# One result table for both mixtures of experts, with a wait between neighbouring additions only where the expert changes

**Profiler page.** One profiled execution on the slowest core, in us unless ns is written; L12 is line 12 of the kernel. 1 busy time (PEld: TensorE's weight loads), 2 busy tenths in 40 slices (PEclk: granted clock), 3 DMA queues, 4 the chain that ended last, 5 costly groups with the idle time before them and its releaser, 6 DMA issues.

```text
span 1547.1 us, 29960 instructions
## 1 busy us (share of the span) xinstructions
PE 1275.5 (82%) x8722; PEld 1044.8 (68%) x8723; DVE 924.8 (60%) x2309; ACT 727.7 (47%) x1870; POOL 774.5 (50%) x623
## 2 busy tenths in 40 slices
PE   2729999997268999999998999998738199999995
PEld 2718888886146777677776777676538178777774
DVE  6464444443338777878777777877565844444442
ACT  3433333333137666666667657666424233333331
POOL 7615777775014543544453444344357146666664
PEclk9999999998669999999999999999965599999998
DMA  8573444444371617070524425150045424434343
GB/s 284 162 235 60 73 75 76 72 76 77 103 157 56 137 36 156 9 157 24 135 55 109 81 79 111 54 109 2 0 146 187 122 54 64 67 62 67 64 66 45
DMA packets 103713, 143.20 MB, mean 93 GB/s; under 512 B 17520, under 2 KB 69360, under 8 KB 103664
## 3 DMA queue, kind: packets, MB, share of 16 engines
q1 hardware_dynamic: 71408, 87.46, 22.8%
q0 software_dynamic: 27648, 38.36, 15.5%
q10 hardware_dynamic: 4608, 16.78, 3.5%
HBM read 76.62 MB, written 65.94 MB: 92 GB/s over the span
## 4 chain that ended last, share of the span: by engine, by line
PE 63%; DVE 16%; ACT 7%; issue 6%; DMA 5%; POOL 2%; SPq 0%; ACTq 0%; POOLq 0%; DVEq 0%; PEldq 0%
PE psum L73 15%; PE psum L75 12%; PE psum L74 12%; PE psum L1293 6%; ACT p_rows L1100 5%; DVE negmax L1189 5%; PE psum L656 4%; PE psum L1305 3%; PE psum L1234 3%; PE psum L583 3%; PE psum L650 2%; PE psum L576 2%; PE psum L1242 2%; DVE p_rows L1124 1%; DMA out_rows<-y,ids 1%
## 5 line engine op out<-in xcount | busy, mean ns | idle before, releaser
L1124 POOL TENSOR_SCALAR p_rows<-p_rows,factor 128x128 f32<-128x128 f32 (+3 forms) x256 | 273.8, 1089 | 400.3 <-DVE factor L1198 400.3
L1100 ACT ACTIVATE p_rows<-psum,negmax 128x512 f32<-128x512 f32 (+3 forms) x512 | 263.7, 534 | 134.8 <-DVE negmax L1189 134.8
L680 ACT ACTIVATE h<-psum 128x512 f32<-128x512 f32 x144 | 86.1, 598 | 351.8 <-PE psum L75 351.8
L1189 DVE TENSOR_REDUCE negmax<-psum 128x1 f32<-128x512 f32 (+3 forms) x512 | 209.2, 479 | 52.6 <-PE psum L1242 52.6
L408 POOL DMA_INDIRECT xg<-moe_xf,ids x144 | 142.1, 987 | 123.4 <-DVE ids L562 67.5
L706 DVE TENSOR_TENSOR xt_lo<-psum,xt_hi 128x256 fp32r<-128x256 f32 x144 | 61.1, 425 | 222.1 <-ACT xt_hi L684 222.1
L1293 PE MATMUL psum<-ident,p_rows 128*128 128x128 f32 x1280 | 165.1, 277 | 26.3 <-ACT p_rows L1100 23.2
L1293 PEld LDWEIGHTS psum<-ident,p_rows 128*128 128x128 f32 x1280 | 146.1, 142 | 43.1 <-ACT p_rows L1100 22.6
L73 PE MATMUL psum<-w_hi,ht_lo 128*128 x576 | 173.6, 301 | 0.3
L421 POOL DMA_INDIRECT out_rows<-y,ids x72 | 114.2, 1586 | 97.8 <-DMA out_rows<-y,ids 92.7
L74 PE MATMUL psum<-w_lo,ht_hi 128*128 x576 | 160.7, 279 | 0.0
(11 more groups left out here) (163 smaller groups left out, 2802.1 us busy)
## 6 DMA issues: line engine op xcount, KB each, us to landing
staged<-in_w ACTq DMA_DIRECT2D x32, 512.0 KB, 3.7
q_rows<-q_rows_d SPq DMA_DIRECT2D x64, 192.0 KB, 8.1
k_rows<-k_rows_d SPq DMA_DIRECT2D x64, 192.0 KB, 8.7
moe_xf<-xf SPq DMA_DIRECT2D x16, 512.0 KB, 4.2
q_rows_d<-xn_or_qk SPq DMA_DIRECT2D x24, 256.0 KB
k_rows_d<-xn_or_qk SPq DMA_DIRECT2D x24, 256.0 KB
x_rows<-in_x SPq DMA_DIRECT2D x4, 1024.0 KB, 14.3
x_after_first<-x_rows SPq DMA_DIRECT2D x4, 1024.0 KB, 8.8
```

The source lines that it names most:

```text
L680: act.activation(m.h[p][:], hb[p][:], ACT.Gelu).then_inc(self.gelu_done, 1)
L1100: last = act.activation(m.rows_of(h)[:, IN_ROWS[i]:IN_ROWS[i] + (i + 1) * P], s[:, AT_QUERY[i]:AT_QUERY[i] + (i + 1) * P], ACT.Exp, bias=m ...
L1124: last = eng.tensor_scalar(m.rows_of(h)[:, cut], m.rows_of(h)[:, cut], m.factor[h % 2][:, i:i + 1], None, ALU.mult)
L1189: dve.tensor_reduce(m.negmax[:, i, h % GH:h % GH + 1], s[:, AT_QUERY[i]:AT_QUERY[i] + (i + 1) * P], AX.X, ALU.max, negate=True).then_inc(s ...
```

**Starting point.**

| what | before |
|---|---|
| time, median of 3 | 1549.23 us |
| profiled execution: its time, its span | 1548.85 us, 1547.1 us |
| TensorE, VectorE, ScalarE, GpSimd busy | 82%, 60%, 47%, 50% of the span |
| first mixture, 200 to 378 us: TensorE, GpSimd busy | 174.30 and 124.94 of 178 us |
| second mixture, 1250 to 1515 us: TensorE, GpSimd busy | 247.18 and 166.63 of 265 us |
| attention, 445 to 1125 us: TensorE, GpSimd busy | 627.21 and 297.56 of 680 us |
| shares of the chain that ended last | TensorE 63%, VectorE 16%, ScalarE 7%, issue 6%, DMA 5%, GpSimd 2% |

**Computes.**

```python
x = x + 0.5 * ffn(layernorm(x))    # 8 experts, each row goes to its best 2
x = x + attention(layernorm(x))    # 16 heads, 512 x 512 scores per head, causal
x = x + 0.5 * ffn(layernorm(x))

def ffn(x):
    rn = layernorm(x) * ln_gamma + ln_beta
    probs = softmax(rn @ gate_w.T)
    rw, sel = top_k(probs, 2)
    comb = sum(one_hot(sel, 8) * rw[..., None], axis=1)
    h = gelu(einsum('nc,efc->enf', x, w1))
    y = einsum('enf,ecf->enc', h, w2)
    return einsum('enc,ne->nc', y, comb)
```

**Modification.** Both mixtures now use one table. The first addition waits for the table to be filled, additions 1 and 2 wait for their predecessor, and each later addition waits for the landing count of the other parity that stands in a small table, `landed`. GpSimd reads that count from SBUF into a register. For slot j the count is that of addition j-1 where slot j has another expert than slot j-1, and that of addition j-3 where it has the same one. VectorE works the table out with two further operations while it routes, and GpSimd fills it first with an iota. The second table of the first mixture goes, with its zeroing, and so do the second load of each attention batch (`x_odd`) and GpSimd's sum of the two (`whole`); VectorE's moments wait for the load itself.

```diff
@@ -384,6 +387,8 @@
                 pool.tensor_tensor(w[1][:, cut], m.staged[n % STAGED][:], w[0][:, cut].bitcast(F32), ALU.subtract)\
                     .then_inc(self.lo_done, 1)
 
+        pool.iota(m.landed[:], pattern=[[16, NS // 2], [0, 2]], base=16, channel_multiplier=0)\
+            .then_inc(self.landed_counted, 1)
         done = 0
         for q in range(c.QUARTERS):
             low_parts(range(done, self.EARLY[q]))
@@ -413,8 +418,12 @@
 
             if j == 0:
                 pool.wait_ge(self.sum_started, self.starts)
+            elif len(self.sums) == 1 and j < 3:
+                pool.wait_ge(self.added[1 - j % 2], 16 * ((j - 1) // 2 + 1))
             elif len(self.sums) == 1:
-                pool.wait_ge(self.added[1 - j % 2], 16 * ((j - 1) // 2 + 1))
+                landed = pool.value_load(m.landed[0:1, j - 1:j], min_val=16, max_val=16 * (NS // 2))
+                pool.wait_ge(self.added[1 - j % 2], landed)
+                pool.sem_inc(c.waited, 1)
             elif j > 1:
                 pool.wait_ge(self.added[j % 2], 16 * (j // 2))
             pool.wait_ge(self.y_ready, j + 1)
@@ -538,6 +547,11 @@
         do(dve.tensor_tensor(m.past[:], c.slot_iota[:, 0:NS].unsqueeze(2).to_broadcast(ne),
                              m.endt[:].unsqueeze(1).to_broadcast(ne), ALU.is_ge))
         do(dve.tensor_reduce(m.wsel[:], m.past[:], AX.X, ALU.add))
+        do(dve.scalar_tensor_tensor(out=m.same[:, 0:NS - 1], in0=m.wsel[:, 0:NS - 1], scalar=float(E - 1),
+                                    in1=m.wsel[:, 1:NS], op0=ALU.min, op1=ALU.is_equal))
+        dve.wait_ge(self.landed_counted, 1)
+        do(dve.scalar_tensor_tensor(out=m.landed[:, 0:NS - 1], in0=m.same[:, 0:NS - 1], scalar=-16.0,
+                                    in1=m.landed[:, 0:NS - 1], op0=ALU.mult, op1=ALU.add))
         do(dve.tensor_scalar(m.woff[:], m.wsel[:], float(E - 1), float(WE), ALU.min, ALU.mult))
         do(dve.tensor_scalar(m.wsel[:], m.wsel[:], float(E - 1), float(-E), ALU.min, ALU.add))
         do(dve.tensor_tensor(m.expert_of[:], c.e_iota[:].unsqueeze(1).to_broadcast(ne),
@@ -763,7 +777,6 @@
     at_start, at_end = {}, {}
     if not last:
         at_start[0] = [("load", 1)]
-        at_end[0] = [("whole", 1)]
         at_end[1] = [("moments", 1)]
         at_end[2] = [("norm", 1)]
         places[3] = [("turn_x", 1, 0), ("turn_x", 1, 1), ("qk", 1, 0, 0)]
@@ -985,14 +995,7 @@
 
         def walk(b, order):
             for _, (kind, *a) in numbered(order):
-                if kind == "whole":
-                    pool.wait_ge(self.x_in, 16 * (b + 2))
-                    pool.sem_inc(self.c.waited, 1)
-                    pool.wait_ge(self.x_odd_in, 16 * (b + 2))
-                    pool.sem_inc(self.c.waited, 1)
-                    rows = self.c.x[:, bass.ds(TB * b + TB, TB), :]
-                    pool.tensor_tensor(rows, rows, m.x_odd[:], ALU.add).then_inc(self.x_whole, 1)
-                elif kind == "moments":
+                if kind == "moments":
                     pool.wait_ge(self.var_ready, b + 2)
                     pool.tensor_tensor(m.rstd[:], m.var[:], self.c.minus_half[:, 0:TB], ALU.pow)\
                         .then_inc(self.rstd_ready, 1)
@@ -1048,15 +1051,8 @@
         def walk(b, order):
             for n, (kind, *a) in numbered(order):
                 if kind == "load":
-                    if not isinstance(b, int) or b >= 0:
-                        sp.wait_ge(self.x_in, 16 * (b + 1))
-                        sp.sem_inc(self.c.waited, 1)
-                        sp.wait_ge(self.x_whole, b + 1)
-                        sp.sem_inc(self.c.waited, 1)
-                    even, odd = [d[bass.ds(TB * P * b + TB * P, TB * P), :].rearrange("(t p) c -> p t c", p=P)
-                                 for d in self.x_d]
-                    sp.dma_start(self.c.x[:, bass.ds(TB * b + TB, TB), :], even).then_inc(self.x_in, 16)
-                    sp.dma_start(m.x_odd[:], odd).then_inc(self.x_odd_in, 16)
+                    rows = self.x_d[0][bass.ds(TB * P * b + TB * P, TB * P), :].rearrange("(t p) c -> p t c", p=P)
+                    sp.dma_start(self.c.x[:, bass.ds(TB * b + TB, TB), :], rows).then_inc(self.x_in, 16)
                 elif kind == "qk":
                     _, w, t = a
                     if w == 0 and t == 0 and (not isinstance(b, int) or b >= 0):
@@ -1154,7 +1150,7 @@
                 if kind == "weights":
                     self.dve_weights(dve, range(W_CHUNKS))
                 elif kind == "moments":
-                    dve.wait_ge(self.x_whole, b + 2)
+                    dve.wait_ge(self.x_in, 16 * (b + 2))
                     dve.sem_inc(self.c.waited, 1)
                     for i in range(TB):
                         dve.bn_stats(m.stats[:, i, :], row(b, TB + i)).then_inc(self.stats_done, 1)
@@ -1356,7 +1352,7 @@
             moe_memory = MoeMemory(nc, scope)
         with ExitStack() as scope:
             attention_memory = AttentionMemory(nc, scope)
-        first = Moe(core, moe_memory, "moe1", [nc.dram_tensor(f"x_after_first{i}", [ROWS, C], F32, kind="Internal") for i in range(2)])
+        first = Moe(core, moe_memory, "moe1", [nc.dram_tensor(f"x_after_first{i}", [ROWS, C], F32, kind="Internal") for i in range(1)])
         attention = Attention(core, attention_memory, first)
         second = Moe(core, moe_memory, "moe2", [out])
         block = ctx.enter_context(nc.Block())
```

More of the change, by code:

```diff
@@ L189, in __init__ @@
         self.ids = sb("ids", [P, NS], I32)
+        self.landed = sb("landed", [P, NS], I32)
         self.expert_of = sb("expert_of", [P, NS, E], F32)
@@ L225, in __init__ @@
             self.past = sb("past", [P, NS, E], BF16)
+            self.same = sb("same", [P, NS], F32)
             self.wsel = sb("wsel", [P, NS], F32)
@@ L285, in __init__ @@
         self.ids_ready = sem("ids_ready")
+        self.landed_counted = sem("landed_counted")
         self.gathered = [sem(f"gathered{i}") for i in range(XG)]
@@ L797, in before_batches @@
 def before_batches():
-    return [("load", 1), ("weights", 0), ("whole", 1), ("moments", 1), ("norm", 1), *[("turn_x", 1, k) for k in range(KC)],
+    return [("load", 1), ("weights", 0), ("moments", 1), ("norm", 1), *[("turn_x", 1, k) for k in range(KC)],
             *[("qk", 1, w, t) for w in range(2) for t in range(2)], *[("v", 1, i, 0) for i in range(TB - 1)]]
@@ L859, in __init__ @@
         self.mv = sb("a_mv", [P, 2, TB], F32)
-        self.x_odd = sb("x_odd", [P, TB, C], F32)
         self.var = sb("a_var", [P, TB], F32)
@@ L904, in __init__ @@
         self.x_in = sem("x_in")
-        self.x_odd_in = sem("x_odd_in")
-        self.x_whole = sem("x_whole")
         self.stats_done = sem("stats_done")
```

**Outcome.** The kernel now needs 1.8% less time.

The changed kernel takes 1521.41 us (median of 4 runs, 1519.5 to 1523.24) beside 1549.55 us for the kernel before: a ratio of 0.9819, 95% interval 0.9800 to 0.9837, or 28.1 us less. Its profiled execution has a span of 1521.2 us, 25.9 us under that of before.

A forecast was written before the change was run, and what follows sets the result against it. The prediction took TensorE to bound the first mixture and the chain of additions waiting on landings the second; -35 + 4 - 5 + 1 = -35 us gave 1514 us, range 1501 to 1546.

The forecast's parts named there:

- The main cause: Second mixture's additions: without the landing wait, except at about 7 expert changes, 4.09 us a slot becomes about 3.6; 35 us won.
- TensorE's pace in the first mixture: First mixture before: TensorE busy 98% of the time sets 3.55 us a slot, the pace the second might reach.
- The register read: GpSimd's added read and wait in both mixtures: mostly hidden or absorbed, about 3.6 us a slot; 4 us lost in first.
- The feared case: Read not overlapped, GpSimd's loop about 3.95 us: first mixture loses 28 us, second wins 10; about 1563 us; slower, chance 0.16.
- The term that was mis-sized: First mixture with one table: both mixtures at about 3.6 us a slot, so 4 us lost in the first.
- the forecast 0.5: At an expert change an addition slips by about 0.5 us, which GpSimd mostly recovers.
- the whole gain that the prediction gave for the first one's pace: Second mixture's additions: 39 us won if it ran at the first one's pace.
- Ahead of attention: Chain through second load and GpSimd's sum, 6.58 and 2.35 us: sum goes, load halves; about 5 us won.
- the other batches would hide their loads and sums: Attention batches other than the one ahead of attention hide their second load and sum; GpSimd idle over half of attention.
- VectorE's two operations: Two small added operations on VectorE: cost about 1 us in all.

**Why the prediction was right.**

The forecast was 1514 us in a range of 1501 to 1546, a gain of 35 us; 1521.41 us were measured, a gain of 28.1 us. The direction and the main mechanism held; one term was mis-sized.

- **The main cause.** In the second mixture each of 71 additions waited for the landing of the one before, at 4.09 us a slot. The forecast was that it would go to about 3.6 us a slot and win 35 us. Its 72 additions went from 290.7 to 257.9 us, 32.7 us won, and its loop to 3.57 us a slot, with TensorE busy 99% of it. With a wait for the neighbour put back at every slot, and all else of the change kept, the kernel took 1581.67 us, both mixtures at 4.05 to 4.07 us a slot: the lifted waits are the gain. TensorE's pace in the first mixture was the right measure for what the second would become.
- **The register read.** It was taken as partly exposed, 4 us lost in the first mixture. In the loop it cost nothing: 229.45 us for 64 slots with it, 229.44 before. Its 0.29 us run in GpSimd's sequencer and overlap the start of an addition. With the same waits as constants and no read, the loop was as fast (229.1 us). The feared case, a loop of 3.95 us a slot and 1563 us, did not come; GpSimd's shortest loop stayed at 3.19 us. The 0.7 us that this case put on top of a loop of 3.26 us had no row behind it; the read and the two instructions behind it took 0.46 us, out of the way of the additions.
- **The term that was mis-sized.** The first mixture's loss was put at 4 us, as a slower pace, with "about 7" waits that GpSimd would mostly recover from. It lost 8.5 us: 1.1 at additions 1 and 2, which wait for the one before, and 7.4 in the last five additions. The 7 changes inside the mixture were indeed recovered from: each took 4.5 to 4.7 us and the slots behind it mostly 3.19. That is a slip of about 1 us and not the forecast 0.5, which is what the same waits as constants show (4.0 to 4.1 us); the other 0.5 us is the register form of the wait. But the empty slots behind the last expert also count as changes, 5 in the first mixture and 4 in the second, at 4.5 us each, and behind them no work is left to catch up with. With the spare rows of even and odd slots kept apart, so that these waits fall, the last five additions took 14.7 and 14.8 us instead of 22.5 and 21.2, and the kernel 1503.81 us. The second mixture's additions then spanned 251.5 us, 39 less than before: the whole gain that the prediction gave for the first one's pace, of which its own empty slots had taken 6.4 us. The diff had it: `same` compares the expert numbers of two slots and takes the minimum with 7 on one side only, and an empty slot has number 8.
- **Ahead of attention.** 5 us were forecast, and the stretch from the last addition to the first scores fell from 66.6 to 61.5 us. That the other batches would hide their loads and sums was right too: from the first to the last scores it took 652.1 us before and 652.7 after.
- **VectorE's two operations.** They were put at about 1 us in all. Each runs 0.23 us in each mixture, and from the last mixture's first load of weights to its first gather it took 102.5 us instead of 101.7.
- **What stays open.** Some 3 us of the profiled execution went to stretches with a lower granted clock at the end of attention (0.86, before 0.93) and at the start of the second mixture (0.63, before 0.76). At the end of attention the 16 products of the probabilities with the values took 4.05 us in the changed kernel and 2.38 us before, but 2.37 us again in the kernels with constants and with the spare rows in turn, which have the same attention, and 4.07 us with the new wait in the second mixture alone, which has the attention of before. So it isn't tied to the change in any way that these runs show, and its cause stays open.

One part of the change by itself did not pay, by the traces: with the new wait in the second mixture alone, and the first one's two tables kept, attention's first scores came at 443.9 us instead of 446.8. The difference in total time (1518.11 and 1521.41 us) is within the intervals. With one table and the spare rows in turn they came at 439.3 us; so it was the empty slots' waits that ate what one table wins.

**What to carry to other kernels.**

Where two stages with the same work run at different paces, the faster one's pace is a good estimate of what lifting the slower one's wait will bring: here 3.59 us a slot in the faster one before the change, and 3.57 in the other after it. A wait that depends on the data costs little where the queue has slack to recover, but count the cases at the end, padding and empty slots above all: what waits there is exposed whole. And look where added instructions run: a register read in the sequencer was hidden in every slot, and only the wait as an instruction of its own showed, by 0.5 us, where the engine stood waiting.

**What the runs showed of the hardware.**

GpSimd's register read from SBUF took 0.29 us at the median (0.283 to 0.503) and overlapped the start of an indirect transfer of the slot before; two further sequencer instructions of the same line followed in 0.17 us. The page "DMA: Bandwidth & Descriptors" of the Trainium skill (Latency and other measured facts) gives a floor of about 600 ns for a `tensor_load`, without saying from which memory; the trace doesn't agree, and its 288 ns decide.

A wait on a register in an instruction of its own started the next addition 0.8 us after the landing, a wait on a constant 0.27 us after it. The read has no part in the 0.5 us: in each of the 23 slots that waited it started 3.3 to 4.1 us before the wait ended, so it was over long before, and the 0.8 us run from the end of the wait instruction (L426, 0.02 us) to the start of the addition. Why an addition that is issued behind such an instruction starts later than one that carries its wait itself, no run shows.

Two additions in flight into one table at rows that differ ran as fast as two into two tables: 229.45 and 229.44 us for 64 slots, at the pace that TensorE, busy 99%, set in both. The same page of the Trainium skill (Rules for kernel authors) says that an accumulating transfer reads its destination and writes it later, so that another write to the same bytes in between is lost, and to wait for the earlier one. That is why the wait at a change of expert has to stay; no run here shows such a loss.
